# DeepFM on one core: layer two moved behind the next block's slices, and a reordered last block

## The diff under test

Layer two of every block now follows all seven slices of the next block on TensorE, and VectorE reads its result (`finish_rows`) after the relu of the next block's layer zero. For block 15, layer one's output is in two halves of 64 columns in different banks and its matmuls take turns between the halves; layer two's result lies in a bank of its own; the embedding, linear and part sums are small GpSimd operations. Layer zero of blocks 6 and 14 uses the undivided 256-wide form, and the first row ids are worked out for two gathers, then for twelve, instead of fourteen at once.

```diff
@@ -18,7 +18,8 @@
 TAIL_SLICE = QUADS
 BLOCKS = 16
 RING = 4
-WHOLE = range(6)
+HEAD = 2
+WHOLE = (0, 1, 2, 3, 4, 5, 6, 14)
 QUARTERS = P // BLOCK
...
+        l1_halves = [l1_out[:, 0:H2 // QUARTERS // 2], l0_split[BLOCKS % 2][0][:, H2 // QUARTERS // 2:H2 // QUARTERS]]
+        last_l2_out = l0_split[BLOCKS % 2][1][:, 0:H3 // QUARTERS]
...
@@ -226,8 +237,10 @@
 
             pool.wait_ge(ids_ready, 1)
             for at, (k, b) in enumerate(gather_order()):
+                if at == HEAD:
+                    pool.wait_ge(ids_ready, 2)
                 if at == FIRST:
-                    pool.wait_ge(ids_ready, 2)
+                    pool.wait_ge(ids_ready, 3)
                 if k == TAIL_SLICE:
                     gather(pair_gathered[b], pair_rows[:, b, :], at)
                 else:
@@ -235,23 +248,59 @@
                         pool.wait_ge(x_ready[b - RING], SLICES)
                     gather(gathered[b % RING][k], quad_rows[:, k, b, :], at)
 
+            n = BLOCKS - 1
+            half_rows = slice(n % 2 * PAIR, (n % 2 + 1) * PAIR)
+            pool.wait_ge(x_ready[n], SLICES)
+            last_lin = quad_rows[:, :, n, D:D + 1]
+            nc.gpsimd.tensor_tensor(emb_thirds[:], x_t[:, 0:3, cols[n]], x_t[:, 3:6, cols[n]], ALU.add
+                                    ).then_inc(last_emb_step, 1)
+            nc.gpsimd.tensor_tensor(lin_thirds[:], last_lin[:, 0:3], last_lin[:, 3:6], ALU.add
+                                    ).then_inc(last_lin_step, 1)
+            pool.wait_ge(last_emb_step, 1)
+            nc.gpsimd.tensor_tensor(emb_sum[:, cols[n]], emb_thirds[:, 0], emb_thirds[:, 1], ALU.add
+                                    ).then_inc(last_emb_step, 1)
+            pool.wait_ge(last_lin_step, 1)
+            nc.gpsimd.tensor_tensor(quad_lin[:, n:n + 1], lin_thirds[:, 0], lin_thirds[:, 1], ALU.add
+                                    ).then_inc(last_lin_step, 1)
+            pool.wait_ge(last_emb_step, 2)
+            nc.gpsimd.tensor_tensor(emb_sum[:, cols[n]], emb_sum[:, cols[n]], emb_thirds[:, 2], ALU.add
+                                    ).then_inc(last_emb_step, 1)
+            pool.wait_ge(last_lin_step, 2)
+            nc.gpsimd.tensor_tensor(quad_lin[:, n:n + 1], quad_lin[:, n:n + 1], lin_thirds[:, 2], ALU.add
+                                    ).then_inc(last_lin_step, 1)
+            pool.wait_ge(last_emb_step, 3)
+            nc.gpsimd.tensor_tensor(emb_sum[0:PAIR, cols[n]], emb_sum[0:PAIR, cols[n]],
+                                    x_t[0:PAIR, TAIL_SLICE, cols[n]], ALU.add).then_inc(last_emb_ready, 1)
+            pool.wait_ge(squares_ready, n + 1)
+            nc.gpsimd.tensor_scalar(part[:, n:n + 1], quad_sq[:, n:n + 1], -0.5, None, ALU.mult
+                                    ).then_inc(last_part_step, 1)
+            pool.wait_ge(last_lin_step, 3)
+            pool.wait_ge(last_part_step, 1)
+            nc.gpsimd.tensor_tensor(part[:, n:n + 1], part[:, n:n + 1], quad_lin[:, n:n + 1], ALU.add
+                                    ).then_inc(last_part_step, 1)
+            pool.wait_ge(last_part_step, 2)
+            pool.wait_ge(pair_part_ready, n // 2 + 1)
+            nc.gpsimd.tensor_tensor(part[half_rows, n:n + 1], part[half_rows, n:n + 1],
+                                    pair_part[half_rows, n // 2:n // 2 + 1], ALU.add).then_inc(last_part_ready, 1)
+
...
-            row_ids(0, slice(0, FIRST))
+            row_ids(0, 1, slice(0, HEAD), slice(0, HEAD))
+            row_ids(0, 2, slice(HEAD, FIRST), slice(HEAD, FIRST))
...
+            def finish_rows(n, out_):
+
+                dve.wait_ge(l2_done, n + 1)
+                nc.vector.scalar_tensor_tensor(r3[:, n, :], out_, 0.0, out_weight, ALU.max, ALU.mult,
+                                               accum_out=dnn[:, n:n + 1]).then_inc(dnn_ready, 1)
+
+            def turn_layer_one(n, part_, wide, from_):
+                piece = slice(part_ * wide, (part_ + 1) * wide)
+                nc.vector.tensor_scalar(r2[:, n, piece], from_, 0.0, None, ALU.max).then_inc(r2_ready, 1)
+                dve.wait_ge(r2_ready, n + part_ + 1)
+                nc.vector.transpose(h2_t[:, n, part_ * wide // BLOCK:(part_ + 1) * wide // BLOCK, :],
+                                    r2[:, n, piece].rearrange("p (c i) -> p c i", i=BLOCK)
+                                    ).then_inc(h2_t_ready, 1)
+
             for n in range(BLOCKS):
                 more = n + 1 < BLOCKS
                 last = not more
@@ -333,36 +396,33 @@
                     nc.vector.transpose(h1_t[:, n, part_ * wide // BLOCK:(part_ + 1) * wide // BLOCK, :],
                                         r1[:, n, piece].rearrange("p (c i) -> p c i", i=BLOCK)
                                         ).then_inc(h1_t_ready, 1)
+                if last:
+                    finish_rows(n - 1, l2_out)
+                    for part_ in range(2):
+                        dve.wait_ge(l1_done, n + part_ + 1)
+                        turn_layer_one(n, part_, H2 // QUARTERS // 2, l1_halves[part_])
+                    finish_rows(n, last_l2_out)
+                    break
                 if n > 0:
+                    finish_rows(n - 1, l2_out)
                     dve.wait_ge(dnn_ready, n)
                     nc.vector.tensor_copy(l2_out, l2_bias).then_inc(l2_biased, 1)
                     finish_part(n - 1)
-                if more:
-                    if n % 2 == 0 and n + 2 < BLOCKS:
-                        turn_pair(n + 2)
-                    turn_quads(n + 1, [early])
+                next_to_last = n + 2 == BLOCKS
+                if next_to_last:
+                    nc.vector.tensor_copy(l1_halves[1], l1_bias[:, H2 // QUARTERS // 2:]).then_inc(last_biased, 1)
+                    nc.vector.tensor_copy(last_l2_out, l2_bias).then_inc(last_biased, 1)
+                if n % 2 == 0 and n + 2 < BLOCKS:
+                    turn_pair(n + 2)
+                turn_quads(n + 1, [early])
                 sum_block(n)
-                if more:
-                    turn_quads(n + 1, [early + 1])
+                turn_quads(n + 1, [early + 1])
                 dve.wait_ge(l1_done, n + 1)
-                for part_ in range(2 if last else 1):
-                    wide = H2 // QUARTERS // (2 if last else 1)
-                    piece = slice(part_ * wide, (part_ + 1) * wide)
-                    nc.vector.tensor_scalar(r2[:, n, piece], l1_out[:, piece], 0.0, None, ALU.max).then_inc(r2_ready, 1)
-                    dve.wait_ge(r2_ready, n + part_ + 1)
-                    nc.vector.transpose(h2_t[:, n, part_ * wide // BLOCK:(part_ + 1) * wide // BLOCK, :],
-                                        r2[:, n, piece].rearrange("p (c i) -> p c i", i=BLOCK)
-                                        ).then_inc(h2_t_ready, 1)
-                if more:
-                    nc.vector.tensor_copy(l1_out, l1_bias).then_inc(l1_biased, 1)
-                    turn_quads(n + 1, [early + 2])
-                else:
+                turn_layer_one(n, 0, H2 // QUARTERS, l1_out)
+                nc.vector.tensor_copy(l1_out, l1_bias).then_inc(l1_biased, 1)
+                if next_to_last:
                     finish_part(n)
-                dve.wait_ge(l2_done, n + 1)
-                nc.vector.scalar_tensor_tensor(r3[:, n, :], l2_out, 0.0, out_weight, ALU.max, ALU.mult,
-                                               accum_out=dnn[:, n:n + 1]).then_inc(dnn_ready, 1)
-                if more:
-                    turn_quads(n + 1, range(early + 3, SLICES))
+                turn_quads(n + 1, range(early + 2, SLICES))
 
@@ -411,38 +471,60 @@
                 for c in range(M1):
                     if n == 0 and c % (M1 // 2) == 0:
                         pe.wait_ge(w1_loaded[c // (M1 // 2)], 16)
-                    turned = M1 // (4 if n == BLOCKS - 1 else 2)
-                    if c % turned == 0:
-                        pe.wait_ge(h1_t_ready, 2 * n + c // turned + 1)
+                    if c % (M1 // 2) == 0:
+                        pe.wait_ge(h1_t_ready, 2 * n + c // (M1 // 2) + 1)
                     for j in range(QUARTERS):
                         mm = nc.tensor.matmul(in_quarter(l1_out, j), h1_t[:, n, c, :],
                                               quarter(w1_sb[:, c, :], j), start=False, stop=(c == M1 - 1),
                                               skip_group_check=True)
                 mm.then_inc(l1_done, 1)
 
+            def l1_last(n):
+
+                pe.wait_ge(l1_biased, n + 1)
+                pe.wait_ge(last_biased, 2)
+                wide = H2 // QUARTERS // 2
+                for half, chunks in ((0, (0, 1)), (1, (0, 1)), (0, (2, 3)), (1, (2, 3)), (0, (4, 5)), (0, (6, 7)), (1, (4, 5, 6, 7))):
+                    for c in chunks:
+                        if c % 2 == 0 and half == 0:
+                            pe.wait_ge(h1_t_ready, 2 * n + c // 2 + 1)
+                        for j in range(QUARTERS):
```

(80 more changed lines are left out.)

## The program it belongs to

```
emb = emb_tables[f_idx, x_sparse]            # [512, 26, 32]
lin = lin_tables[f_idx, x_sparse]
linear_logit = lin.sum(axis=1)
s = emb.sum(axis=1)
fm_logit = 0.5 * ((s * s).sum(axis=-1) - (emb * emb).sum(axis=(1, 2)))
h = concatenate([emb.reshape(512, 832), x_dense], axis=1)   # x_dense: [512, 13]
h = relu(h @ W0 + b0)                        # 1024 wide
h = relu(h @ W1 + b1)                        # 512 wide
h = relu(h @ W2 + b2)                        # 256 wide
return sigmoid(linear_logit + fm_logit + (h @ Wout + bout)[:, 0])
```

## Baseline

| what | value |
|---|---|
| median time, 3 runs | 139.9 us |
| profiled execution, its own time | 140.2 us |
| profiled execution, span | 138.4 us |
| TensorE (PE) busy | 107.4 us, 78% |
| GpSimd (POOL) busy | 95.6 us, 69% |
| VectorE (DVE) busy | 69.2 us, 50% |
| last gather issued (from the span's start) | 128.20 us |
| granted TensorE clock, 112 to 118 us / 118 to 121 us / 121 to 126 us | 1.00 / 0.53 / 0.94 |
| TensorE busy in 112 to 118 us | 2.73 of 6 us |

### Its profile

How to read it: one execution, slowest core, us unless ns; L and a number is a source line. 1 busy time by engine, 2 the same in 40 slices (tenths; PEclk the granted TensorE clock), 3 DMA queues, 4 the chain that set the end, 5 groups by cost and what they waited for, 6 DMA issues and landing times.

```text
span 138.4 us, 7757 instructions
## 1 busy us (share of the span) xinstructions
PE 107.4 (78%) x3136; PEld 82.0 (59%) x3136; DVE 69.2 (50%) x378; ACT 16.0 (12%) x82; POOL 95.6 (69%) x105
## 2 busy tenths in 40 slices
PE   2035865998898989897859886977969864999983
PEld 1001114667484756686749764857758652999872
DVE  3311152218384657555646662826646551646672
ACT  0000510010103102110211012010211020111111
POOL 1777778777877777777877777777777787777200
PEclk9999999999999999999999999999999999599999
DMA  1799999111111111111111121111111121011100
GB/s 31 187 307 366 361 370 312 23 17 17 20 14 23 20 15 20 17 17 20 23 16 16 20 22 15 16 19 22 15 17 20 15 20 18 14 19 19 15 5 1
DMA packets 7206, 8.67 MB, mean 63 GB/s; under 512 B 2774, under 2 KB 5287, under 8 KB 7171
## 3 DMA queue, kind: packets, MB, share of 16 engines
q10 hardware_dynamic: 3047, 6.33, 13.4%
q0 software_dynamic: 3232, 1.71, 11.4%
q1 hardware_dynamic: 892, 0.15, 0.6%
HBM read 8.18 MB, written 0.00 MB: 59 GB/s over the span
## 4 chain that ended last, share of the span: by engine, by line
POOL 60%; issue 20%; PE 10%; DMA 4%; DVE 3%; ACT 0%; DVEq 0%
POOL quad_rows L222 55%; POOL pair_rows L222 6%; PE ps L393 5%; DMA quad_rows<-cyclic,row_id 3%; PE ps L418 3%; PE ps L432 1%; DMA first_slot<-first_slots 1%; DVE h_t L333 1%; DVE r L362 0%; DVE r L330 0%; DVE x_t L276 0%; DVE emb_sum L281 0%; PE ps_row L452 0%; ACT probs L493 0%; DVE h_t L353 0%
## 5 line engine op out<-in xcount | busy, mean ns | idle before, releaser
L222 POOL DMA_INDIRECT quad_rows<-cyclic,row_id x93 | 87.8, 944 | 28.4 <-issue 28.4
L393 PE MATMUL ps<-w_sb,x_t 128*32 128x128 f32 (+1 forms) x1120 | 40.3, 279 | 11.2 <-DVE x_t L276 10.8
L393 PEld LDWEIGHTS ps<-w_sb,x_t 128*32 128x32 f32 (+1 forms) x1120 | 30.0, 111 | 17.6 <-DVE x_t L276 16.8
L418 PE MATMUL ps<-w_sb,h_t 128*32 128x128 f32 x1024 | 33.9, 287 | 5.9 <-DVE h_t L333 3.2
L418 PEld LDWEIGHTS ps<-w_sb,h_t 128*32 128x32 f32 x1024 | 29.7, 116 | 10.8 <-issue 9.3
L384 PE MATMUL ps<-w_sb,x_t 128*32 128x256 f32 (+1 forms) x336 | 27.2, 446 | 10.4 <-DVE x_t L309 5.6
L276 DVE STREAM_TRANSPOSE x_t<-quad_rows 128x32 f32<-128x32 f32 x96 | 17.7, 199 | 24.1 <-DMA quad_rows<-cyclic,row_id 23.3
L384 PEld LDWEIGHTS ps<-w_sb,x_t 128*32 128x32 f32 (+1 forms) x336 | 10.5, 121 | 22.2 <-DMA w_sb<-w 9.3
L330 DVE TENSOR_SCALAR r<-ps 128x128 f32<-128x128 f32 (+1 forms) x34 | 8.9, 263 | 14.7 <-PE ps L384 7.8
L432 PE MATMUL ps<-w_sb,h_t 128*32 128x64 f32 x512 | 11.5, 227 | 0.3 <-DVE h_t L353 0.3
L222 POOL DMA_INDIRECT pair_rows<-cyclic,row_id x8 | 7.7, 959 | 4.9 <-DVE row_id L251 2.7
(11 more groups left out here) (40 smaller groups left out, 52.1 us busy)
## 6 DMA issues: line engine op xcount, KB each, us to landing
quad_rows<-table SPq DMA_DIRECT2D x288, 0.1 KB
w_sb<-w ACTq DMA_DIRECT2D x7, 512.0 KB, 9.3
w_sb<-w ACTq DMA_DIRECT2D x2, 1024.0 KB, 14.4
quad_rows<-table ACTq DMA_DIRECT2D x96, 0.1 KB
quad_rows<-cyclic,row_id POOLq DMA_INDIRECT x93, 3.1
w_sb<-w ACTq DMA_DIRECT2D x1, 312.0 KB
pair_rows<-cyclic,row_id POOLq DMA_INDIRECT x8, 3.3
spread<-spreads ACTq DMA_DIRECT2D x1, 128.0 KB, 11.0
```

The source lines that it names most:

```text
L222: pool.indirect_dma_start(out=dst, out_offset=None, in_=cyclic, in_offset=bass.IndirectOffsetOnAxis(ap=row_id[:, at:at + 1], axis=0),).the ...
L393: mm = nc.tensor.matmul(in_quarter(l0_halves(n)[half], j), x_t[0:rows_, k, cols[n]], quarter(w0_sb[0:rows_, k, :], j)[:, some], start=(i = ...
L418: mm = nc.tensor.matmul(in_quarter(l1_out, j), h1_t[:, n, c, :], quarter(w1_sb[:, c, :], j), start=False, stop=(c == M1 - 1), skip_group_c ...
```

## Expected

GpSimd's 101 gathers, one every 1.25 us, set most of the time; the change acts only after 117.75 us. Savings of 0.45 + 0.5 + 0.03, near 1.0 us, turn 139.9 into 138.9 us, 8 times in 10 between 138.1 and 140.3.

## Timing with the edit

Slower: a run takes 3.4% more time than it did.

The changed kernel took 144.66 us (median of 4 runs, 144.43 to 145.80) against 140.03 us beside it: a ratio of 1.0343, 95% interval 1.0295 to 1.0392. The span grew by 4.2 us, from 138.4 to 142.6 us.

What follows compares the result with a forecast made beforehand.

Steps and rivals of the forecast that it cites:

- the end of the kernel as following VectorE's last read of layer two at a fixed distance: Kernel's end: after 117.75 us TensorE and VectorE are the chain, so savings there turn 139.9 into 138.9 us.
- the predicted gain: Whole kernel: 0.45 + 0.5 + 0.03, near 1.0 us, so 139.9 becomes 138.9 us.
- The rival: After block 15's last slice: GpSimd's ten operations, 0.9 us each, end at 140.1; time about 143.6 us; slower by over 2%: 0.05.
- The gathers: Up to 113.23 us on the chain: one every 1.25 us, not shortened except by some hundredths at the start.
- First term: End of block 15's layer zero: with layer two behind the slices it ends 0.3 to 0.6 us earlier.
- VectorE's read of block 14's layer two at 130.50: Before block 15's last two slices: this read precedes their transposition, so TensorE starts them only at 131.02.
- Second term: Block 15, layer zero's end to the last read of layer two: shrinks from 4.16 to about 3.6 us.
- block 14's layer two did fit into the wait for the first relu: Block 15, behind layer zero: block 14's layer two, 0.42 us, fits into the wait for the first relu.
- the step that VectorE's embedding sum holds layer one's relu: Block 15: the sum at 134.11, 0.42 us long, stands just ahead of the relu; layer one's matmuls are issued by 134.23.

## Afterwards

### Why the prediction was wrong

**The main cause: GpSimd's drain.** The prediction took the end of the kernel as following VectorE's last read of layer two at a fixed distance. That step failed. The kernel also ends only when GpSimd's queue has drained (the drain is the instruction that closes the queue), and the drain ended 8.3 us after GpSimd's last instruction, whether that was a gather or a small operation: in the kernel before near 137.5, after the change at 142.4, while SyncE had been ready at 139.9. Of these 4.9 us, 0.9 came with the later last gather and 4.0 with the ten small operations behind it, the last of which ended at 134.07. With block 15's sums alone put back on VectorE, the time fell from 144.66 to 140.5 us, which is 4.2 of the 4.6 us. A single unused addition of 0.25 us, added to the kernel before, made the span 140.0 us when it ran at 131.2 and 144.9 us when it ran at 136.1, against 138.4 without it. The profile before already held the warning: a drain of 23.3 us from 114.2 on GpSimd's queue, ending 0.9 us before the span did. Busy shares and the chain of waits don't show it.

The drain hid a second loss. SyncE's 139.9 would have given a span near 140.1 us (an estimate: that time and the 0.2 us from the drain's end to the span's), still 1.7 us above 138.4 where the prediction had 1.0 us below. So both terms of the predicted gain failed as well.

**The rival was priced wrongly, too.** The prediction named GpSimd's ten small operations as its strongest risk, by their own length, at 0.9 us each. They took 0.18 to 0.38 us each and were done at 134.07, some 3 us before TensorE used the embedding sum (136.89). As arithmetic they were cheap; as GpSimd's last instructions they were expensive. That this rival's time, 143.6 us, lies only 1.1 us from the measured one is coincidence: it took the ten to end at 140.1, six us too late, and knew of no drain.

**The gathers.** The prediction counted on a last gather at 128.20 us or some hundredths earlier. It was issued at 129.11. The first gather was no earlier (3.26 against 3.20; with the first row ids split it began at 3.08 to 3.26 over four kernels, without at 3.18 to 3.21 over three), and from it on they came one every 1.258 us instead of 1.250: the mean of the gathers of four features rose from 944 to 951 ns. That was so in both kernels with the ten operations, also with layer one undivided, and in none without them: with the sums put back it is 944 ns and the last gather 128.21. One added addition didn't do it (944 and 943 ns). So the ten operations belong to it, but by what mechanism a program's later instructions lengthen earlier gathers was not settled.

**First term, layer zero 0.3 to 0.6 us earlier.** The prediction held that VectorE's read of block 14's layer two at 130.50 kept it from transposing the last two slices. That step failed too: the data of these two slices landed at 130.72 and 130.89, and VectorE transposed them at 130.75 and 130.91, straight behind each landing. In the kernel before with one addition put on GpSimd at 131.2, layer two in its old place, the read came 0.9 us sooner and VectorE then waited 0.90 us for the landing; the transpositions and block 15's first relu (131.94) came no sooner. The wait had two causes that ended together, and the change takes away one. Nor is a gain shown by the kernels with layer two in its new place: with the sums on VectorE the first relu began at 131.63, with layer one undivided too at 131.81, while with layer two in its old place it began at 131.94, 131.94 and 131.61. These go with the landing of the last slice (130.63, 130.69, 130.89, 130.88, 130.53). In the changed kernel, with the last gather 0.9 us late, it landed at 131.49 and the first relu began at 132.72, 0.8 us later than before.

**Second term, 4.16 us behind layer zero down to 3.6.** It became 5.14 us (132.72 to 137.86). A stall of 1.13 us in TensorE's layer one did that: with layer one undivided it was gone, and the stretch took 4.19 us (132.28 to 136.47) with the sums on GpSimd and the same 4.19 us with them on VectorE (131.81 to 136.00). One part came true: block 14's layer two did fit into the wait for the first relu, as layer one began 0.65 us behind that relu's start, against 0.66 before. But the step that VectorE's embedding sum holds layer one's relu failed: before the change the sum ended at 134.74 and the relu began at 134.67, but layer one's last matmul ended at 134.56 anyhow by the timeline, whose matmul ends are modelled. Two waits ended together, and taking one away gave nothing.

The stall goes with the halves: it was there in both kernels with them (1.13 and 0.64 us) and in neither of the two without. Halves make 64-wide matmuls, twice as many instructions for the same arithmetic: 126 matmul instructions took 2.2 us of TensorE's time, after 32 narrow ones of layer two, where 64 wide ones took 1.99 us. In both kernels TensorE stopped behind the same 99th instruction of layer one, among matmuls that wait for nothing in the program. That it had run out of instructions is an inference. In the changed kernel one packet of 16 KiB on the instruction queue landed in layer one at 134.64, and TensorE went on at 136.11, 1.47 us later; with the sums on VectorE it landed at 133.08 and TensorE went on at 134.53, 1.45 us later. The two stalls differ in length and yet ended equally long after the landing. But the trace doesn't say for which engine the packet was, and one also landed in layer one of the two kernels without a stall. The Trainium skill, "Runtime: NRT & Kernel Launch", section "Instruction fetch mechanics", says that instructions come in blocks of 16 KiB, 256 instructions each, and that the cost of crossing a block is mostly hidden. This case's profile agrees on the block's size (24 instruction packets, 0.39 MB). The stall of 1.13 us shows a place where it was not hidden, if the inference holds.

**Layer two's new place.** With the sums and layer one both put back, what is left of the change (above all layer two behind all slices, the undivided layer zero of blocks 6 and 14, the split first row ids) took 1.0004 times the kernel before (0.9975 to 1.0033). There was little to win: with GpSimd's last gather ending at 129.15 and 8.3 us of drain behind it, no span under about 137.7 us was open (an estimate), 0.7 us less than the 138.4 of before, so the predicted gain of 1.0 us could not have been reached even had both terms come true. The executions bear this floor out: of 25 of the kernel before, run beside the experiments, four had a span of 137.7 us and none a shorter one.

### What to carry to other kernels

Before work is moved to an idle engine, look at what ends the kernel on that engine's queue: after gathers, GpSimd's closing drain took 8.3 us from its last instruction, so a cheap addition late on GpSimd moved the whole end. Read the queue's own instructions at the closing barrier, which busy time and the chain leave out; they also give the floor for any gain at the tail. When a transposition seems held by the instruction ahead of it, look when its data landed: both can end together. And when matmuls are halved in width to hand over their first half sooner, they are twice as many instructions: check that TensorE doesn't stall between them.

### What the runs showed of the hardware that was not expected

- GpSimd's drain ended 8.3 us after the end of its last instruction in all seven kernels, whether that was the last gather (before, and with the sums on VectorE), the last of ten operations, or one added addition, early or late. The drain at the start of the kernel, after four memsets and no gather, took 0.17 to 0.19 us. Whether the 8.3 us belong to the gathers was not tried.
- Ahead of the first operation behind the gathers stand two short instructions that configure GpSimd, here in the kernel after:

```profile
L255 POOLq MODIFY_POOL_CONFIG  x2: 43/43/43, 130.1 to 130.1; - x2
L255 POOL TENSOR_TENSOR emb_thirds<-x_t x1: 382/382/382, 131.8 to 131.8; 128x96 f32<-128x96 f32 x1
```

  The Trainium skill, "GPSIMD Engine Reference", section "Instruction dispatch", gives approximately 6 us of code loading for the first call to freshly loaded GpSimd code, counted from such a configuration. This trace shows no such load here: the operation began 1.75 us after the last gather's end, 0.1 us after the slice it waited for was transposed, so a load took 1.75 us at most.
- Ten small operations after the gathers went with gathers 7 ns longer each on the mean (951 against 944 ns), in both kernels that have them and from the first gather on (1.17 against 1.08 us).
